# Gated experts sorted by batches through DRAM: top-2 tiles instead of all experts, up weights streamed from a register's address, inner tiles turned by TensorE

## The chip, the cores and the metric

One core of a Trainium2 chip runs the whole program in one launch. The metric is the device time of that launch in microseconds (us), lower is better. Profiles are of one execution, taken by the hardware profiler. TensorE is PE (its weight loads are PEld), VectorE is DVE, ScalarE is ACT, GpSimd is POOL, SyncE is SP.

## The reference

A stack of four layers on x (64 sequences of 64 tokens, 128 features, float32) with a context of the same size. Each layer adds two parts to x, each scaled by the tanh of a gate:

- layer 0: cross attention (x0); then a block that has its own attention (f0) and 8 gated experts of 256 inner columns, of which each token takes the two of the highest gate logits, weighted by their softmax
- layer 1: cross attention (x1); then a Switch block, 8 experts of 512 inner columns, one per token, with Gelu and the gate's probability as weight
- layer 2: single-head cross attention; then a layer of quantised choices
- layer 3: cross attention (x3); then a mixture of 32 small experts, 6 per token

The gated experts, where most of the change lies:

```python
topw, topi = jax.lax.top_k(rprobs, TOPK)            # TOPK = 2 of E = 8
topw = topw / jnp.sum(topw, axis=-1, keepdims=True)
wfull = zeros((T, E)).at[arange(T)[:, None], topi].set(topw)
for e in range(E):
    g = jax.nn.silu(h @ w1.T) * (h @ w3.T)          # w1, w3: 256 x 128 of expert e
    out = out + (g @ w2[e].T) * wfull[:, e:e + 1]
```

## The kernel before, in words

The program is a list of nine parts (`k.program`), run one after the other on all engines: `Attention` x0, `Attention` f0, `Experts` f0, `Attention` x1, `Switch`, `WholeAttention`, `Choices`, `Attention` x3, `Mixture`. Every engine waits at a part's start until the other engines have drained the last one (`enter`, `s_part`). x stays in SBUF as `k.X`, 32 tiles of 128 tokens, 128 features each; a group is 4 tiles (512 tokens), 8 groups in all. Within a part each engine has its own in-order list of work, and semaphores with counted values order them (`wait_ge`, `then_inc`).

`Experts` f0 is dense. For each group and each of the 8 experts, `up` makes four products of 128 x 512, each of three TensorE passes over rounded high and low parts (`product`, L118 to L120). ACT applies Silu (L1090), DVE multiplies (L1142), `down` runs 8 matmuls into a 128 x 512 bank (L1051) and DVE adds the result, weighted by the token's weight or zero, to X (L1120). Routing (`Route`: statistics, normalising, gate logits, choice of two) of the next group is laid between the experts of this one. Six of the 8 groups run in a hardware loop.

`Attention` x1 begins with SP's loads of the context (L580), the statistics and normalising of X on DVE (`layer_stats`, L589; L418), and on PE the keys (L258), then the transposes of xn (L238). POOL builds blocked keys (L555) and the rstd of each group (L601).

`Switch` sorts the tokens by their one expert. It computes logits of all tiles, then slots (`slots`), then POOL scatters 32 tiles of normalised rows to `sorted_dram` (L1503, one indirect DMA each). SP loads them back in chunks. Then 39 tiles of one expert each: `turn` (L1272), `up` with the token tile as the stationary operand and 512 columns of weights streamed at a register's address (L1277), a bias sum on DVE (L1455), Gelu on ACT (L1348), four transposes (L1284), a copy (L1353), four down matmuls (L1292), a sum on DVE (L1461). SP stores the results, and POOL gathers them back by slot, 32 indirect DMAs (L1508), and DVE adds them to X (L1468).

`WholeAttention` runs its 8 groups in hardware loops on PE, ACT, DVE and POOL; on PE a 1-column matmul `pe_gate` (L625) stands ahead of two of its steps; DVE adds the result to X (L781).

`Mixture` is sorted like Switch, with 37 tiles; its results go by indirect DMA straight to the output (L2254), and ACT normalises each tile as it comes back (L1941).

`load_late(0)` on SP, behind x0's context loads, writes the blank rows of the two sorted tensors, and loads the f0 and f2 weights.

## Time and profile before

| | |
|---|---|
| time, 3 runs | median 2009.37 us (2008.95 to 2011.67) |
| the profiled execution | 2008.28 us, span 2006.4 us from first to last instruction |
| PE busy | 1604.9 us, 80% of the span |
| DVE busy | 1279.7 us, 64% |
| ACT busy | 743.6 us, 37% |
| POOL busy | 497.8 us, 25% |
| mean granted TensorE clock | 0.895 of full speed |
| chain that ended last | PE 55%, DVE 16%, issue 10%, POOL 6%, DVEq 6%, ACT 3%, DMA 2% |

Busy time counts instructions of the engine; register, semaphore and DMA-issuing instructions are not in it. The chain that ended last is followed back from the last instruction to whatever released each one. It shows the parts in order of time, and so where each begins: f0's experts at 448.1 us, x1 at 788.9, Switch at about 960, WholeAttention at 1186.4, Choices at about 1253.2.

### The profile page before, as it was taken

What the parts mean: (1) busy time and instruction counts of PE and PEld (TensorE: products, weight loads), DVE (VectorE), ACT (ScalarE), POOL (GpSimd) and SP (SyncE); (2) the same over time, 40 slices, a digit from 0 to 9 for tenths busy, and PEclk for the clock granted to TensorE, in tenths of its full rate; (3) what the DMA queues carried; (4) which work ended last, traced back from release to release, by engine and by line L of the source; (5) the groups of instructions that cost most, each with busy time, mean ns of one, the idle gap of its engine ahead of it and who ended that gap; (6) DMA issues with size and microseconds to landing.
All of it is one profiled execution on the core that took longest, in us unless ns stands there. A gap on an engine that the chain in (4) does not pass through costs nothing.

```text
span 2006.4 us, 39807 instructions
## 1 busy us (share of the span) xinstructions
PE 1604.9 (80%) x13746; PEld 1190.4 (59%) x13746; DVE 1279.7 (64%) x3472; ACT 743.6 (37%) x1317; POOL 497.8 (25%) x609
## 2 busy tenths in 40 slices
PE   5999588877999998899519626898899501999998
PEld 3666255556888886566517513455466501888887
DVE  4776477767776675787504337686778683566654
ACT  2555133442333332566115313233566101444443
POOL 3232133320000000332250141565342215111111
PEclk9999699998999998999659858799999655999999
DMA  2042000000000000022120122000000003000000
GB/s 103 12 118 94 0 1 2 1 2 1 1 0 0 0 0 11 17 77 108 67 88 27 38 57 57 1 1 11 18 17 2 10 10 118 7 10 8 9 10 8
DMA packets 36968, 56.29 MB, mean 28 GB/s; under 512 B 3382, under 2 KB 28345, under 8 KB 35648
## 3 DMA queue, kind: packets, MB, share of 16 engines
q1 hardware_dynamic: 32032, 44.79, 6.8%
q0 software_dynamic: 4768, 9.25, 1.4%
q8 instruction: 106, 1.74, 0.4%
q14 instruction: 62, 0.51, 0.1%
HBM read 38.36 MB, written 15.99 MB: 27 GB/s over the span
## 4 chain that ended last, share of the span: by engine, by line
PE 55%; DVE 16%; issue 10%; POOL 6%; DVEq 6%; ACT 3%; DMA 2%; POOLq 1%; ACTq 0%; SPq 0%
PE psum L1051 5%; PE psum L221 4%; PE psum L1896 3%; PE psum L209 3%; PE psum L197 3%; PE psum L118 3%; PE psum L120 2%; PE psum L119 2%; PE psum L1853 2%; PE psum L1852 2%; PE psum L1854 2%; PE psum L191 2%; PE psum L248 2%; DVE psum L433 2%; DVEq L432 2%
## 5 line engine op out<-in xcount | busy, mean ns | idle before, releaser
L601 POOL TENSOR_TENSOR rstd<-veps,minus_half 128x4 f32<-128x4 f32 x62 | 62.7, 1011 | 601.5 <-DVE veps L594 298.9
L431 DVE TENSOR_REDUCE top<-psum 128x16 f32<-128x1024 f32 x128 | 156.1, 1219 | 53.1 <-PE psum L197 52.7
L364 ACT ACTIVATE work<-psum 128x1024 f32<-128x1024 f32 x128 | 131.4, 1026 | 151.9 <-DVE psum L433 151.3
L555 POOL TENSOR_SCALAR work<-work,const,zero 128x512 f32<-128x512 f32 x240 | 186.5, 797 | 0.0
L357 ACT ACTIVATE work<-psum 128x512 f32<-128x512 f32 x256 | 138.8, 595 | 115.8 <-PE psum L209 115.5
L433 DVE TENSOR_TENSOR psum<-psum,top 128x1024 f32<-128x1024 f32 x128 | 157.8, 1233 | 9.9 <-issue 0.4
L221 PEld LDWEIGHTS psum<-Vblk,work 128*64 128x64 f32 x4096 | 130.2, 138 | 42.0 <-issue 22.8
L197 PE MATMUL psum<-work 64*64 64x512 f32 x1024 | 147.9, 651 | 6.1 <-issue 3.3
L209 PEld LDWEIGHTS psum<-const,work 128*128 128x128 f32 x1024 | 116.2, 143 | 60.4 <-issue 48.9
L221 PE MATMUL psum<-Vblk,work 128*64 128x64 f32 x4096 | 146.4, 224 | 5.7 <-DVE work L445 5.6
L1090 ACT ACTIVATE work<-psum 128x512 f32<-128x512 f32 x128 | 75.8, 599 | 194.9 <-PE psum L120 194.8
L209 PE MATMUL psum<-const,work 128*128 128x128 f32 x1024 | 139.1, 280 | 0.0
L1051 PEld LDWEIGHTS psum<-arena_a,work 128*128 128x128 f32 x1024 | 124.0, 192 | 5.9
L1051 PE MATMUL psum<-arena_a,work 128*128 128x128 f32 x1024 | 124.4, 275 | 0.0
L118 PE MATMUL psum<-HThigh,f_high 128*128 (+1 forms) x256 | 109.5, 428 | 17.4 <-DVE work L1142 17.4
L1142 DVE TENSOR_TENSOR work<-psum,work 128x512 f32<-128x512 f32 x128 | 85.6, 688 | 52.3 <-ACT work L1090 47.1
L2254 POOL DMA_INDIRECT out_dram<-work,arena_b x37 | 36.3, 982 | 273.9 <-DVE work L2206 264.8
L120 PE MATMUL psum<-HThigh,w_low 128*128 (+1 forms) x256 | 102.9, 402 | 0.0
L119 PE MATMUL psum<-HTlow,f_high 128*128 (+1 forms) x256 | 102.8, 402 | 0.0
L1852 PE MATMUL psum<-f_high,hx_high 128*128 (+1 forms) x259 | 99.5, 384 | 1.1 <-DVEq L112 1.1
L1853 PE MATMUL psum<-f_low,hx_high 128*128 (+1 forms) x259 | 90.6, 350 | 0.0
L1854 PE MATMUL psum<-f_high,hx_low 128*128 (+1 forms) x259 | 90.5, 349 | 0.0
(381 smaller groups left out, 3394.2 us busy)
## 6 DMA issues: line engine op xcount, KB each, us to landing
work<-ctx_t_dram SPq DMA_DIRECT2D x32, 256.0 KB, 3.1
arena_b<-f_w_dram SPq DMA_DIRECT2D x2, 2048.0 KB, 11.9
arena_a<-f_w_dram SPq DMA_DIRECT2D x2, 1984.0 KB, 20.6
arena_a<-f_w_dram SPq DMA_DIRECT2D x2, 1536.0 KB, 11.7
mixed_dram<-blank SPq DMA_DIRECT2D x3, 900.0 KB, 10.2
arena_b<-mixed_dram SPq DMA_DIRECT2D x3, 900.0 KB, 7.5
work<-f_b_dram SPq DMA_DIRECT2D x1, 2560.0 KB, 10.8
X<-x_dram SPq DMA_DIRECT2D x1, 2048.0 KB, 12.5
```

The source lines that it names most:

```text
L118: pe.matmul(out, weights[0], x[0], start=True, stop=False)
L119: pe.matmul(out, weights[0], x[1], start=False, stop=False)
L120: return pe.matmul(out, weights[1], x[0], start=False, stop=True)
L197: last = pe.matmul(k.bank[2 * (c % 2) + n][b * S:(b + 1) * S, :], k.QT[gp][rows, at:at + S], k.Kblk[gp][rows, 2 * c + b, :, :], start=not ...
L209: last = pe.transpose(k.bank[4 + half][:, p * P:(p + 1) * P], k.probs[c % 2][:, at:at + P], ident)
L221: last = pe.matmul(k.bank[6][b * S:(b + 1) * S, p * S:(p + 1) * S], k.PT[c % 2][:, p * P + b * S:p * P + (b + 1) * S], k.Vblk[gp][:, at:at ...
L357: act.activation(k.PT[c % 2][:, half * GT:(half + 1) * GT], k.bank[4 + half][:, :], ACT.Copy).then_inc(s["PT"], 1)
L431: dve.tensor_reduce(top, sc, AX_X, ALU.max)
L433: dve.tensor_tensor(sc, sc, top.unsqueeze(2).broadcast_to([P, H, S]), ALU.subtract).then_inc(s["shifted"], 1)
L555: last = pool.tensor_scalar(k.Kblk[gp][:, :, h, :], src, CONST(k.const, "head")[:, h:h + 1], k.zero[:, 0:1], ALU.mult, ALU.add)
L1051: last = pe.matmul(k.bank[4 + e % 2][:, c * P:(c + 1) * P], k.hid[e % 2][:, f, c * P:(c + 1) * P], self.down_w[:, e, f, :], start=(f == 0) ...
L1852: pe.matmul(out, x[0], k.w3_parts[0][:, bass.ds(at, cols)], start=True, stop=False)
```

## The change

**Experts f0** (class `Gated` in place of `Route` and `Experts`). The 32 tiles are routed in 4 batches of 8. Each batch: statistics on DVE, power on POOL, normalising on ACT, transposes and gate logits on PE, the choice of two and their weights on DVE, and places by matmuls with tables of ones. Each expert has a region of 4096 rows of 576 bytes in DRAM (`region_dram`: x, 8 weights, 8 row numbers), so a batch can be scattered as soon as its own places are known: 16 indirect DMAs per batch on POOL, 64 in all. When all have landed, SP loads 71 tiles (2 x 32 + 7) one by one, each at a row taken from a register, 8 buffers deep. Each tile belongs to one expert: one transpose, one float32 up matmul of 512 columns at a register's address, Silu, product, two transposes, two down matmuls, a scaling by the token's weight, and an indirect DMA to `parts_dram` (first and second choice in separate halves). The three-pass products with split weights are gone.

**x1.** The two halves of `parts_dram` are added to X by accumulating DMAs on POOL, two per group; the second waits for the first, and DVE's statistics of a group wait for the second.

**Switch.** The scattered rows hold raw x with rstd, shift, share and row number (528 bytes); POOL copies x into them. Per tile ACT normalises, PE transposes, DVE copies the turned tile and the 512 columns of up weights to a fixed buffer; up is four matmuls with the weights stationary and the token tile streamed, so the inner tile comes out turned; Gelu is four operations with a bias column. The result, x + share * y, goes by indirect DMA to `next_dram` at once. Store, gathers and final sums are gone.

**WholeAttention.** X is loaded from `next_dram` by groups; its hardware loops are unrolled on PE, ACT, DVE and POOL, and `pe_gate` is gone.

**Late loads.** SP also writes zeros to the regions, 17 DMAs, 18.9 MB (computed from the shapes). The diff, cut:

```diff
+            if self.kind == "x1" and n < GROUPS:
+                dve.wait_ge(s[f"both{n}"], past[f"both{n}"] + 16)
...
+        def bring(i, g):
+
+            if self.kind != "x1" or g >= GROUPS:
+                return
+            if i == 1:
+                pool.wait_ge(s[f"half{g}"], past[f"half{g}"] + 16)
+            at = slice(g * TPG, (g + 1) * TPG)
+            pool.dma_start(k.X[:, at, :], k.parts_dram[i, :, at, :], accum_op=ALU.add).then_inc(s[f"{('half', 'both')[i]}{g}"], 16)
...
+            for g in range(3):
+                bring(0, g)
+            for g in range(2):
+                bring(1, g)
...
+            bring(0, g + 3)
+            bring(1, g + 2)
...
-            pe_gate(pe, k)
...
+        def bring(g):
+            at = slice(g * TPG, (g + 1) * TPG)
+            sp.dma_start(k.X[:, at, :], k.x_dram[:, at, :]).then_inc(s[f"got{g}"], 16)
...
+    BATCH, RING, READ, BACK = 8, 3, 8, 6
...
+        def turn(j):
+            i = j % self.READ
+            pe.wait_ge(s[f"in{i}"], past[f"in{i}"] + 16 * (j // self.READ + 1))
+            at_least(pe, s["xT"], j - 1, past["xT"])
+            pe.transpose(k.bank[j % 2][:, 0:P], self.sorted(j, "x"), ident).then_inc(s["xTp"], 1)
+
+        def up(j, e):
+            pe.wait_ge(s["xT"], past["xT"] + j + 1)
+            at_least(pe, s["hid"], j - 1, past["hid"])
+            pe.matmul(k.bank[2 + j % 2], self.at(f"xT{j % 2}"), k.arena_a[:, bass.ds(e * 2 * F0, 2 * F0)],
+                      start=True, stop=True).then_inc(s["up"], 1)
+
+        def turn_inner(j):
+            pe.wait_ge(s["hid"], past["hid"] + j + 1)
+            at_least(pe, s["hidT"], j - 1, past["hidT"])
+            for f in range(F0 // P):
+                last = pe.transpose(k.bank[4 + j % 2][:, f * P:(f + 1) * P], self.at(f"hid{j % 2}")[:, f * P:(f + 1) * P],
+                                    ident)
+            last.then_inc(s["pT"], 1)
+
+        def down(j, e):
+            pe.wait_ge(s["hidT"], past["hidT"] + j + 1)
+            at_least(pe, s["Y"], j - 1, past["Y"])
+            for f in range(F0 // P):
+                last = pe.matmul(k.bank[6 + j % 2][:, 0:P], self.at(f"hidT{j % 2}")[:, f * P:(f + 1) * P],
+                                 down_w[:, bass.ds(e * F0 + f * P, P)], start=(f == 0), stop=(f == F0 // P - 1))
+            last.then_inc(s["y"], 1)
...
+        for j in range(PAIR_TILES + 3):
+            if j < PAIR_TILES:
+                owner[j] = pe.value_load(self.owner(j), min_val=0, max_val=E0 - 1)
+                turn(j)
+            if 1 <= j <= PAIR_TILES:
+                up(j - 1, owner[j - 1])
+            if 2 <= j <= PAIR_TILES + 1:
+                turn_inner(j - 2)
+            if j >= 3:
+                down(j - 3, owner[j - 3])
...
+            for c in range(self.BATCH):
+                last = act.activation(self.rows(b)[:, c, 0:D], k.XH[:, b * self.BATCH + c, :], ACT.Copy,
+                                      scale=self.batch("rstd", b)[:, c:c + 1])
+            last.then_inc(s["g_rows"], 1)
...
+        for j in range(PAIR_TILES + 2):
+            if j < PAIR_TILES:
+                turned(j)
+            if j >= 2:
+                turned_inner(j - 2)
+            if 1 <= j <= PAIR_TILES:
+                silu(j - 1)
...
+        def hidden(j):
+            dve.wait_ge(s["silu"], past["silu"] + j + 1)
+            at_least(dve, s["pT"], j - 1, past["pT"])
+            dve.tensor_tensor(self.at(f"hid{j % 2}"), k.bank[2 + j % 2][:, F0:2 * F0], self.at(f"silu{j % 2}"), ALU.mult)\
+                .then_inc(s["hid"], 1)
+
+        def result(j):
+            e = dve.value_load(self.owner(j), min_val=0, max_val=E0 - 1)
+            i = j % self.BACK
+            dve.wait_ge(s["y"], past["y"] + j + 1)
+            if j >= self.BACK:
+                dve.wait_ge(s[f"back{i}"], past[f"back{i}"] + 16 * (j // self.BACK))
+            dve.scalar_tensor_tensor(out=self.at("row_id").bitcast(I32)[:, i:i + 1], in0=self.at("empty")[:, j:j + 1],
+                                     scalar=float(1 << 20), in1=self.sorted(j, "id")[:, bass.ds(e, 1)], op0=ALU.mult,
+                                     op1=ALU.add)
+            dve.tensor_scalar(self.at(f"out{i}"), k.bank[6 + j % 2][:, 0:P], self.sorted(j, "w")[:, bass.ds(e, 1)], None,
+                              ALU.mult)
+            dve.drain().then_inc(s["Y"], 1)
...
+        statistics(0)
+        statistics(1)
+        for b in range(self.nb):
+            choose(b)
+            if b + 2 < self.nb:
+                statistics(b + 2)
+            weigh(b)
+            place(b)
+        owners()
+        for g in range(GROUPS):
+            residual(g)
+        for j in range(PAIR_TILES + 3):
+            if 1 <= j <= PAIR_TILES:
+                hidden(j - 1)
+            if j >= 3:
+                result(j - 3)
...
+        def scatter(b, lo, hi):
+            if b == 0 and lo == 0:
+                pool.wait_ge(k.s_emptied, 16 * k.fills)
+            pool.wait_ge(s["g_rows"], past["g_rows"] + b + 1)
+            pool.wait_ge(s["g_weights"], past["g_weights"] + b + 1)
+            pool.wait_ge(s["g_slots"], past["g_slots"] + b + 1)
+            for n in range(lo, hi):
+                at = b * 2 * self.BATCH + n
+                pool.indirect_dma_start(k.region_dram, bass.IndirectOffsetOnAxis(slot[:, at:at + 1], 0),
+                                        self.rows(b)[:, n // 2, :], None).then_inc(s[f"g_sent{b % self.RING}"], 16)
+
+        rstd(0)
+        rstd(1)
+        for b in range(self.nb):
+            scatter(b, 0, self.BATCH)
+            if b + 2 < self.nb:
+                rstd(b + 2)
+            scatter(b, self.BATCH, 2 * self.BATCH)
+        for j in range(PAIR_TILES):
+            i = j % self.BACK
+            pool.wait_ge(s["Y"], past["Y"] + j + 1)
+            pool.indirect_dma_start(k.parts_rows, bass.IndirectOffsetOnAxis(self.at("row_id").bitcast(I32)[:, i:i + 1], 0),
+                                    self.at(f"out{i}"), None, bounds_check=2 * B * S - 1, oob_is_err=False)\
+                .then_inc(s[f"back{i}"], 16)
...
+        for j in range(PAIR_TILES):
+            i = j % self.READ
+            at = i * GATED_ROW
+            first = sp.value_load(self.at("first_row").bitcast(I32)[0:1, j:j + 1], min_val=0, max_val=E0 * REGION)
+            at_least(sp, s["Y"], j - self.READ + 1, past["Y"])
+            sp.dma_start(self.at("in")[:, at:at + GATED_ROW], k.region_dram[bass.ds(first, P), :]).then_inc(s[f"in{i}"], 16)
...
+        def up(j):
             pe.wait_ge(s["xT"], past["xT"] + j + 1)
-            at_least(pe, s["biased"], j - 1, past["biased"])
-            pe.matmul(k.bank[2 + j % 2][:, :], self.at(f"xT{j % 2}"), up_w[:, bass.ds(e * F1, F1)],
-                      start=True, stop=True).then_inc(s["up"], 1)
-
-        def turn_hidden(j):
+            pe.wait_ge(s["fetched"], past["fetched"] + j + 1)
+            at_least(pe, s["hid"], j - 1, past["hid"])
+            for f in range(F1 // P):
+                last = pe.matmul(k.bank[2 + j % 2][:, f * P:(f + 1) * P], self.at(f"up{j % 2}")[:, f * P:(f + 1) * P],
+                                 self.at(f"xT{j % 2}"), start=True, stop=True)
+            last.then_inc(s["up"], 1)
+
+        def down(j, e):
             pe.wait_ge(s["hid"], past["hid"] + j + 1)
-            at_least(pe, s["hidT"], j - 1, past["hidT"])
-            for f in range(F1 // P):
-                last = pe.transpose(k.bank[4 + j % 2][:, f * P:(f + 1) * P],
-                                    self.at(f"hid{j % 2}")[:, f * P:(f + 1) * P], ident)
-            last.then_inc(s["pT"], 1)
...
+        def normalise(j):
+            i = j // self.CHUNK
+            if j % self.CHUNK == 0:
+                act.wait_ge(s[f"in{i}"], past[f"in{i}"] + 16)
+            at_least(act, s["xTp"], j - 1, past["xTp"])
+            act.activation(self.at(f"sx{j % 2}"), self.sorted(j, "x"), ACT.Identity, bias=self.sorted(j, "shift"),
+                           scale=self.sorted(j, "rstd")).then_inc(s["sxn"], 1)
...
+        def gelu(j, e):
+            act.wait_ge(s["up"], past["up"] + j + 1)
             at_least(act, s["y"], j - 1, past["y"])
+            for f in range(F1 // P):
+                at = slice(f * P, (f + 1) * P)
+                last = act.activation(self.at(f"hid{j % 2}")[:, at], k.bank[2 + j % 2][:, at], ACT.Gelu_apprx_tanh,
+                                      bias=self.at("b1")[:, bass.ds(e * (F1 // P) + f, 1)])
+            last.then_inc(s["hid"], 1)
...
+        def turned(j):
+            dve.wait_ge(s["xTp"], past["xTp"] + j + 1)
+            dve.tensor_copy(self.at(f"xT{j % 2}"), k.bank[j % 2][:, 0:P]).then_inc(s["xT"], 1)
...
+            at_least(dve, s["up"], j - 1, past["up"])
+            dve.tensor_copy(self.at(f"up{j % 2}"), k.arena_b[:, bass.ds(e * F1, F1)]).then_inc(s["fetched"], 1)
...
-        def add(t):
-            if t % 8 == 0:
-                dve.wait_ge(s[f"back{t // 8}"], past[f"back{t // 8}"] + 8 * 16)
-            x = k.X[:, t, :]
-            dve.scalar_tensor_tensor(out=x, in0=self.rows(t), scalar=self.at("share")[:, t:t + 1], in1=x,
-                                     op0=ALU.mult, op1=ALU.add)
+            dve.tensor_tensor(self.at(f"pre{j % 2}")[:, 0:D], k.bank[6 + j % 2][:, 0:P], self.at("b2")[:, bass.ds(e * D, D)],
+                              ALU.add)
+            dve.drain()
+            i = j % self.RING
+            if j >= self.RING:
+                dve.wait_ge(s[f"back{i}"], past[f"back{i}"] + 16 * (j // self.RING))
+            dve.scalar_tensor_tensor(out=self.at(f"result{i}"), in0=self.at(f"pre{j % 2}")[:, 0:D],
+                                     scalar=self.sorted(j, "share"), in1=self.sorted(j, "x"), op0=ALU.mult, op1=ALU.add)\
+                .then_inc(s["Y"], 1)
...
+            pool.tensor_copy(self.rows()[:, at, 0:D], k.X[:, at, :]).then_inc(s["f1_raw"], 1)
...
-            pool.indirect_dma_start(self.rows(t), None, k.results_dram, bass.IndirectOffsetOnAxis(slot[:, t:t + 1], 0))\
-                .then_inc(s[f"back{t // 8}"], 16)
+        for j in range(SLOT_TILES):
+            i = j % self.RING
+            pool.wait_ge(s["Y"], past["Y"] + j + 1)
+            pool.indirect_dma_start(k.x_rows, bass.IndirectOffsetOnAxis(self.sorted(j, "id").bitcast(I32), 0),
+                                    self.at(f"result{i}"), None, bounds_check=B * S - 1, oob_is_err=False)\
+                .then_inc(s[f"back{i}"], 16)
...
+            for a in range(0, E0 * REGION + P, half):
+                b = min(a + half, E0 * REGION + P)
+                sp.dma_start(self.region_dram[a:b, :].rearrange("(j p) d -> p j d", p=P),
+                             zeros.broadcast_to([P, (b - a) // P, GATED_ROW])).then_inc(self.s_emptied, 16)
```

## Rows read from the trace of the kernel before

**Rows 1.** Windows (start:end, length, then busy us of each engine, granted clock, DMA share, GB/s).

```profile
core 0: us, PE busy (x) PEld busy (x) DVE busy (x) ACT busy (x) POOL busy (x), PEclk, DMA share, GB/s
131.00:165.00 34.00, 34.00 (x408) 22.52 (x403) 25.77 (x56) 18.65 (x28) 8.21 (x11) 1.00 0.94 302
448.10:788.90 340.80, 316.21 (x1888) 276.44 (x1888) 240.49 (x849) 102.23 (x159) 8.20 (x8) 0.97 0.00 0
788.90:960.00 171.10, 148.07 (x1952) 96.91 (x1952) 126.46 (x268) 96.22 (x145) 56.57 (x77) 0.94 0.16 62
...
1039.00:1137.50 98.50, 92.99 (x585) 70.08 (x585) 38.37 (x78) 51.87 (x118) 0.00 (x0) 0.96 0.16 47
1137.50:1186.40 48.90, 0.00 (x0) 0.00 (x0) 8.76 (x32) 0.00 (x0) 30.29 (x32) 0.52 0.20 55
1186.40:1253.20 66.80, 45.63 (x384) 25.42 (x384) 47.05 (x200) 24.60 (x43) 9.11 (x9) 0.86 0.23 63
```

**Rows 2.** Chain in order of time, one tile of Switch (start, length, what).

```profile
1072.21 0.86 PE psum L1277 x2
1073.07 0.44 PE psum L1284 x4
1073.51 0.89 PE psum L1292 x8
```

**Rows 3.** Two lines of ACT in Mixture: count, duration ns min/median/max, first and last.

```profile
L1951 ACT ACTIVATE work<-psum x37: 377/377/378, 1699.6 to 1987.1; 128x256 f32<-128x256 f32 x37
...
L1941 ACT ACTIVATE work<-arena_b x37: 480/489/493, 1695.0 to 1974.7; 128x128 f32<-128x128 f32 x37
```

**Rows 4.** Timeline, DVE in the Switch loop (start, length, operation, idle before).

```profile
1084.73 0.69 DVE L1455 TENSOR_TENSOR work<-psum,work 128x512 f32<-128x512 f32 x1 [0.68 <-PE psum L1277]
```

**Rows 5.** Lines of POOL: two scatters (one with its landing) and a copy.

```profile
L1503 POOL DMA_INDIRECT sorted_dram<-work x32: 954/958/1213, 997.4 to 1036.8; - x32
...
DMA to landing us min/median/max: 2.2/2.2/2.5
...
L2254 POOL DMA_INDIRECT out_dram<-work,arena_b x37: 980/981/995, 1715.0 to 1997.8; - x37
...
L2243 POOL COPY arena_b<-X x8: 605/606/617, 1572.4 to 1589.8; 128x512 f32<-128x512 f32 x8
```

**Rows 6.** Chain in order of time, end of Switch's loop and start of its gathers.

```profile
1137.15 0.30 DVE work L1461
...
1140.60 0.74 issue
```

**Rows 7.** Page, DMA issues: count, KB each, median us from issue to landing.

```profile
work<-ctx_t_dram SPq DMA_DIRECT2D x32, 256.0 KB, 3.1
```

**Rows 8.** Timeline, start of Mixture.

```profile
1566.21 0.33 SPq L2263 DMA_DIRECT2D work<-sort_dram  x1
...
1569.62 0.87 DVE L1986 BATCH_NORM_STATS2 bn<-X 128x6 f32<-128x128 f32 x4 [3.48 <-DMA work<-sort_dram]
```

**Rows 9.** Timeline, start of the experts part.

```profile
448.37 0.87 DVE L879 BATCH_NORM_STATS2 bn<-arena_b 128x6 f32<-128x128 f32 x4
449.32 0.38 DVE L882 BATCH_NORM_AGGREGATE mv<-bn 128x2 f32<-128x6 f32 x4
...
450.32 0.42 DVE L107 TENSOR_SCALAR work<-arena_a 128x512 int32<-128x512 int32 x1
...
455.08 1.87 PE L852 MATMUL psum<-att_w,hT 128*128 128x8 f32 x8 [0.84 <-ACT hT L863]
```

**Rows 10.** Page, costliest groups: two of POOL (count, busy, mean ns).

```profile
L601 POOL TENSOR_TENSOR rstd<-veps,minus_half 128x4 f32<-128x4 f32 x62 | 62.7, 1011 | 601.5 <-DVE veps L594 298.9
...
L555 POOL TENSOR_SCALAR work<-work,const,zero 128x512 f32<-128x512 f32 x240 | 186.5, 797 | 0.0
```

**Rows 11.** Timeline, x1's first transposes.

```profile
795.06 1.09 PE L238 MATMUL psum<-const,xn 128*128 128x128 f32 x4 [0.93 <-ACT work L342]
```

**Rows 12.** Timeline, a group's sum in WholeAttention.

```profile
1240.66 1.13 DVE L781 SCALAR_TENSOR_TENSOR X<-psum,rsum,X 128x128 f32 x4 [0.28 <-issue]
```

More of the change, by code:

```diff
@@ L164, in __init__ @@
             | {n: TILES for n in ("scores", "shifted", "exp", "pv", "attn")} | {n: 2 * TILES for n in ("pT", "PT")}
-            | {n: 0 if self.rope else 8 * GROUPS for n in ("ctx0", "ctx1")})
+            | {n: 0 if self.rope else 8 * GROUPS for n in ("ctx0", "ctx1")}
+            | {f"{n}{g}": 16 * (kind == "x1") for n in ("half", "both") for g in range(GROUPS)})
         if self.rope:
@@ new lines, in choose, with weigh @@
+            token = self.table("token")[:, b * self.BATCH:(b + 1) * self.BATCH].unsqueeze(2).broadcast_to(self.eight)
+            dve.scalar_tensor_tensor(out=self.column(b, "id"), in0=marks[:, :, 1, :], scalar=float(B * S), in1=token,
+                                     op0=ALU.mult, op1=ALU.add)
+        def weigh(b):
+            share, ex = self.at("share").rearrange("p (c i) -> p c i", i=2), self.batch("ex", b)
+            dve.wait_ge(s["exp"], past["exp"] + b + 1)
+            dve.tensor_scalar(self.at("whole1"), ex, 1.0, None, ALU.add)
@@ new lines, in residual @@
+        def residual(g):
+            at = slice(g * TPG, (g + 1) * TPG)
+            dve.scalar_tensor_tensor(out=k.X[:, at, :], in0=k.XH[:, at, :], scalar=k.gates[:, 4:5], in1=k.X[:, at, :],
+                                     op0=ALU.mult, op1=ALU.add)
+        dve.wait_ge(s["g_tables"], past["g_tables"] + 16)
+        dve.tensor_scalar(self.earlier(0), self.table("region"), 1.0 / P, None, ALU.mult)
+        statistics(0)
+        statistics(1)
+        for b in range(self.nb):
+            choose(b)
[3 more added lines that the diff above has]
+            place(b)
@@ new lines, in gated_constants @@
+def gated_constants():
+    c = np.zeros((P, GATED_W.width), np.float32)
+    row = np.arange(P)
+    GATED_W(c, "before")[:] = row[:, None] < row[None]
+    GATED_W(c, "ones")[:] = 1.0
+    GATED_W(c, "first")[:] = E0 - np.arange(E0)[None]
+    GATED_W(c, "region")[:] = REGION * np.arange(E0)[None]
+    GATED_W(c, "start")[:] = np.arange(PAIR_TILES)[None] * P
+    GATED_W(c, "number")[:] = np.arange(E0)[None]
+    GATED_W(c, "line")[:] = np.arange(PAIR_TILES)[None] * P + row[:, None]
+    GATED_W(c, "token")[:] = row[:, None] * TILES + np.arange(TILES)[None]
+    return c
@@ new lines @@
+PAIR_TILES = 2 * TILES + E0 - 1
+GATED_COLS = Columns([("x", D), ("w", E0), ("id", E0)])
+GATED_ROW = GATED_COLS.width
+GATED_W = Columns([("before", P), ("ones", P), ("first", E0), ("region", E0), ("start", PAIR_TILES), ("number", E0),
+                   ("line", PAIR_TILES), ("token", TILES)])
+GATED_BUF = Columns([("rows", 3 * 8 * GATED_ROW), ("in", 8 * GATED_ROW), ("hT", 2 * GT), ("tables", GATED_W.width)]
+                    + [(f"{n}{i}", F0) for n in ("silu", "hid", "hidT") for i in range(2)]
+                    + [(f"xT{i}", P) for i in range(2)] + [(f"out{i}", D) for i in range(6)]
+                    + [("marks", 2 * 8 * 2 * E0), ("each", 8 * 2 * E0), ("ranked", 8 * 2 * E0), ("past_end", PAIR_TILES * E0)]
+                    + [(n, 8 * E0) for n in ("a", "lower", "both0", "both1")]
+                    + [(n, TILES) for n in ("rstd", "ex", "best0", "best1")] + [("slot", 2 * TILES), ("row_id", 6)]
+                    + [(n, 16) for n in ("mv", "share", "place")] + [(n, 8) for n in ("peak", "whole1")]
+                    + [(n, E0) for n in ("earlier0", "earlier1", "sum", "count", "whole", "padded", "ends", "base", "real_end",
+                                         "skip")]
+                    + [(n, PAIR_TILES) for n in ("owned", "owner", "first_row", "empty")])
```

727 lines of the change are left out of this document (333 added, 394 removed).

## The prediction

> **What bounds the kernel now.** I read the page first (80% TensorE busy, 55% of the chain of work on PE), then the chain in order of time to cut the program into its nine parts, then the windows of the parts that the diff touches. [rows 1] are those windows. The reader should see four different limits. In the experts part (448.1 to 788.9, 340.8 us) PE is busy 316 of 341 us at a granted clock of 0.97: PE sets the end. In the third attention (x1, 171.1 us) PE is again the longest. The Switch part is a chain of pieces: routing and then 32 scatters on POOL, up to 1039, the tile loop on PE (93 of 98.5 us), and a piece of 48.9 us in which PE does nothing. WholeAttention (66.8 us) has DVE at 47 us busy plus its waits for POOL. Everything else (the attentions x0 and f0, Choices, x3, Mixture) is the same code in both kernels. The sum is made against the profiled execution, 2008.3 us with a span of 2006.4; the median of the runs shown is 1.1 us above it.
>
> **Experts part.** Before, every token goes through all 8 experts. After, each token goes through 2: 71 tiles of 128 rows, sorted through DRAM. So a stage bound by PE becomes a chain of routing, scattering and a shorter tile loop.
>
> *The tile loop, by PE.* The old Switch loop has nearly the same tile step, so it prices it. In the chain one tile of it takes 2.30 us: the up matmul of 512 moving columns 0.86, four transposes 0.44, four down matmuls 0.89, one transpose 0.11 (the rest between 1073.51+0.89 and the next 0.86) [rows 2]. It already reads weights at an address taken from a register, and PE has no gap there, so I cost the register load at nothing; its cover is PE's queue of matmuls. The new experts' tile has one turn 0.11, one up of 512 columns 0.86, two inner transposes 0.22 and two down matmuls 0.44: 1.63 us. The bound from above is a loop of dependences. After up(j) ends comes one period until turn_inner(j); in it lie two inner transposes (0.22), the pipeline's delay to ACT (about 0.16), ACT's copy and Silu of 256 columns (0.38 each, overlapping by 0.11) and DVE's product of 256 columns (about 0.42, between 0.30 for 128 and 0.69 for 512 columns), plus two hand-overs: about 1.6 us [rows 3, 4, 6]. It just fits; I take 1.68 and keep 1.63 and 1.9 as ends. POOL scatters one result per tile: 1.26 us when it queues them without waiting (32 starts within 39.4 us, of which each works 0.96), but a scatter that starts from a wait needs about 0.8 more ahead of it, 1.8 in all [rows 5, 6]. It falls behind until its waits are already met, so it should follow at 1.68; if not, 1.8 is the pace (+8.5 us). SP loads each tile with a register's address; the trace shows no such load on SP, only 3.1 us from issue to landing for 256 KB [rows 7]. Eight buffers lie ahead, so it costs nothing under 1.68 us of issue per tile. Loop: 71 x 1.68 = 119.3, 3 for the low clock at its start, 3.3 for the last stages: 125.6 us.
>
> *Routing until the first scatter.* The part opens with a wait for its tables, as Mixture does: 3.4 us from SP's issue to DVE's first operation [rows 8]. Statistics of 8 tiles: 2 x (0.87 + 0.38 + 0.2 of drains) and two small operations, 3.4 [rows 9]. Power on POOL 1.0 [rows 10]. ACT normalises 8 tiles from SBUF at 0.49 each, overlapping a little [rows 3]: 3.5. Eight transposes at the low clock 2 x 1.09 = 2.2 [rows 11], two ACT copies of 512 columns at about 0.65 (256 take 0.38), 1.3, eight gate matmuls 2 x 1.87 = 3.7 [rows 9]. Choosing is 12 dependent small operations at 0.28 (a bn_stats is a quarter of 0.87, a 128-column operation 0.30 [rows 6, 9]): 3.4. Then 13 more small ones (3.6) and the statistics of batch 2 (3.4) stand in DVE's order ahead of the slots, and POOL's 0.8. Sum 29.7 us. Later batches need about 11 us of DVE against 20 us of scatters, so they are covered.
>
> *Scatters.* 64 instead of the dense form's none: 64 x 1.26 = 80.6, two powers between them 2.1, and the last one lands 2.2 after its issue instead of 1.26: 83.7 us [rows 5, 10]. DVE works during them. The nearest row with a busy DVE is the scatter in Mixture's loop, 0.98 against 0.96 with DVE idle [rows 5]: no cost. The bound from above is POOL's tensor_scalar beside a busy DVE, 0.80 on average, against 0.61 for its copy of as many columns [rows 5, 10]; the same third on a scatter would be 0.3 each, +19 us. The Trainium skill, SBUF — State Buffer, "Who interferes with whom", says that a VectorE copy or tensor_scalar in a two-port mode locks GpSimd out of the port with which it writes descriptors, for the whole instruction. By that rule each scatter could wait for one such operation. I side with the row, since most of DVE's operations here are products and reductions.
>
> *Ends.* All 64 must have landed before SP loads the first tile (3.3 us), and after the last tile come its product 0.6, 0.8 of POOL's start, 2.3 of landing and 0.3: 4.0 [rows 5, 6]. Experts part: 29.7 + 83.7 + 3.3 + 125.6 + 4.0 = 246.3 us against 340.8: **-94.5**.
>
> *The fill.* 18.9 MB of zeros go out behind the other late loads. In 131 to 165 the queue moved 302 GB/s [rows 1]; at that rate it takes 63 us, at a third of it 190, and it is wanted at 478. PE was busy for all 34.0 us of that earlier burst, so it took nothing from x0. Zero; its cover is the whole f0 attention.
>
> **x1's start.** The residual now comes back by 16 accumulating transfers on POOL. DVE's first statistics wait for two that depend on each other. POOL: 0.8 to start, three issues at 1.26, the first has landed by then or soon after (2.5 us or more), 0.8 again, then 3 to 4 us for the second: both0 about 9.4 us after the part starts, in place of at once. Normalising follows 3.6 us later, at +13. Before, the transposes started at 795.06, 6.2 us in, because they also waited for the context and its keys [rows 11]. **+7**; ends +3 (transfers as quick as a scatter) and +15 (each accumulation twice the plain transfer's 3.1). Later groups: two more issues, 2.5 us on a POOL that is busy 57 of 171 us [rows 1], issued a body ahead: no cost.
>
> **Switch.** Routing: xn becomes a single buffer, +0.1 per group, 0.7 in all. POOL's copy of the rows (0.61 each) lies beside DVE's statistics and normalising of a group, which take longer. Scatters 32 x 1.26 as before. Rows grow from 512 to 528 bytes: +0.3 on the first load. ACT now normalises each tile: +0.5 at the start.
> Loop: four transposes (0.44) go; up is four matmuls of 128 columns, 0.22 each as the down ones are, so 0.89 for 0.86. PE's tile is 0.11 + 0.89 + 0.89 = 1.89. The other engines come close. DVE: product 0.30, drain, scaled sum 0.35, register load, copy of 512 columns 0.42 [rows 9], copy of 128 columns 0.25, about 1.6. ACT: 0.49 and four Gelus at 0.25 to 0.36, 1.5 to 1.9. The loop y(j-2) -> keep -> fetch -> up(j+1) -> down(j) holds about 3.5 us plus a register load in two periods, 1.76 to 1.95 each. I take 1.95; ends 1.89 and 2.30. 39 x (2.30 - 1.95) = 13.7 won.
> End: before, from the last product (1137.15) through the store, 32 gathers and sums to the end of the part at 1186.4 are 49.2 us [rows 1, 6]. Store, gathers and sums go; what is left is the scaled sum 0.45, POOL's start 0.8, a landing 2.3 to 2.7, and 0.3: 4.2. **-45**. Switch: -13.7 - 45.0 + 1.5 = **-57.2**.
>
> **WholeAttention.** X comes from DRAM, and nothing starts ahead of it: +3.1 [rows 7]. Unrolled, DVE loses issue gaps of 0.2 to 0.3 ahead of each sum [rows 12] and a few hundredths on each register-addressed operation: 0.4 x 8 = -3.2. The two 1-column matmuls that go were on PE, which has 21 us of idle in the part [rows 1]. **0**, ends +3 and -6.
>
> **Sum.** 2008.3 - 94.5 + 7 - 57.2 + 0 = 1863.6, and 1.1 for the median: **1865 us**.
>
> **Rivals.**
> (A) As summed; its own range 1855 to 1882. For it: PE without gaps in [rows 2]. 0.55.
> (B) The new tile loops are not PE's. A register load and several dependent small operations per tile hold DVE, ACT, POOL or SP: 2.1 us per tile in the experts (71 x 0.42 = 30) and 2.3 in Switch (13.7 not won): 1865 + 44 = 1909. For it: the tight loops above, and the start of 0.8 in [rows 6]. Against: the same kind of step held PE at 2.30 without gaps. 0.20.
> (C) Shared resources: scatters slowed by DVE or by 576-byte rows to 1.5 us (64 x 0.24 = 15) and x1's accumulations at +15: 1888. 0.13.
> (D) Cheaper: 1.63 and 1.89 per tile (-6), x1 +3 (-4), unrolling -6 more: 1849. 0.10.
> (E) Slower than before: if the experts' pipeline does not overlap and a tile takes its chain. Break-even is 144 us over 71 tiles: 1.68 + 2.0 = 3.7 us per tile, and a tile's whole chain is about 5 us. It would need the register-addressed loads on SP to run one by one at 3.7 us, in reach since a transfer takes 3.1 from issue to landing [rows 7]; eight buffers and asynchronous issue speak against it: 2010 or more. 0.02.
> That the change does not do what it says (still all experts for all tokens) the code excludes: 71 tiles are fixed in it.
>
> **Numbers.** The range reaches from D to just short of B's value: 1848 to 1905. About 0.2% (4 us) is what a measurement of this kernel tells from no change; only E reaches it: faster 0.98, within 0.005, slower 0.015.
>
> **What the next profile would show.** PE at 71 up matmuls of 512 columns, 1.68 us apart; first scatter about 30 us into the part and 64 of them at 1.26; experts part near 246 us; x1's first transposes 13 us in and the rest of it as before; Switch tiles 1.95 apart and 4 us from the last product to the next part. Wrong if: tile periods above 1.8 with PE idle and DVE, POOL or SP named as releaser; scatters longer than 1.3; or x1 starting 15 us late.

## The result, and the profile after

The changed kernel takes 1906.62 us (median of 4, 1906.43 to 1908.8), the kernel before 2009.16 in the same comparison: ratio 0.949, 95% interval 0.948 to 0.951. It is faster by 102.5 us. The forecast was 1865, range 1848 to 1905, so the sign was right and the size missed by 41.6 us, just outside the range. The profiled execution took 1908.8 us, span 1906.5, mean granted clock 0.863.

The chain in order of time again gives the part starts: experts 449.0, x1 724.0, Switch 904.1, WholeAttention 1083.6, Choices 1151.9. Against the same parts before:

| part | before | after | change | forecast |
|---|---|---|---|---|
| experts f0 | 340.8 | 274.9 | -65.9 | -94.5 |
| x1 | 170.6 | 180.1 | +9.5 | +7 |
| Switch | 226.9 | 179.5 | -47.4 | -57.2 |
| WholeAttention | 66.2 | 68.3 | +2.1 | 0 |
| all else | 1201.9 | 1203.6 | +1.7 | 0 |

Windows of the profile after, columns as in [rows 1]: the experts' scatters and tile loop, a stretch inside that loop, and Switch's loop.

```profile
core 0: us, PE busy (x) PEld busy (x) DVE busy (x) ACT busy (x) POOL busy (x), PEclk, DMA share, GB/s
...
477.00:563.00 86.00, 22.97 (x107) 22.59 (x106) 31.62 (x120) 7.83 (x23) 65.45 (x66) 0.50 0.16 55
567.00:715.00 148.00, 139.37 (x638) 85.31 (x638) 64.56 (x213) 71.47 (x213) 69.40 (x71) 0.97 0.23 64
600.00:690.00 90.00, 88.70 (x412) 54.68 (x411) 41.74 (x138) 45.16 (x137) 44.83 (x46) 1.00 0.25 70
...
989.00:1075.00 86.00, 81.90 (x663) 78.02 (x663) 49.20 (x155) 61.03 (x196) 37.35 (x38) 0.96 0.18 48
```

In the stretch 600 to 690 PE looks full, 88.7 of 90 us at full clock, yet the chain of one experts' tile shows more time than its matmuls need:

```profile
628.50 0.22 PE psum L958 x2
628.72 0.45 PE psum L966 x4
629.16 0.23 PE psum L946
629.39 1.06 PE psum L951 x2
```

The up matmul (L951; a float32 matmul stands in the profile as two records, a transpose as one) has 1.06 where one of the same size had 0.86 in [rows 2], and the single transpose (L946) 0.23 where it needs 0.11. The 71 result scatters leave 136.7 us for 70 steps, 1.95 us per tile against the 1.68 forecast. The busy column hides this, since gaps shorter than a modelled end are covered: the mean of one record of L951 is 0.64 us in this stretch, against 0.59 in a stretch of a run without these gaps (600 to 680 in the first experiment). The Trainium skill, Perfetto Trace Analysis, "Tensor Engine Instruction (MATMUL, LD_WEIGHTS)", says that the end of a matmul in a profile is computed from its size and not observed; the trace agrees, as two records of 0.59 us each stand in 0.86 us of the chain. The way to see the gaps is the distance between starts.

The second thing that nobody forecast is at the end of the part. Chain from the last result scatter's issue to x1's first transposes:

```profile
713.17 2.08 DMA parts_dram<-work
...
715.45 8.49 POOLq L2448
723.94 0.59 issue
724.53 5.07 DMA X<-parts_dram
729.60 0.28 issue
729.89 4.79 DMA X<-parts_dram
...
734.77 0.29 DVE bn L607
...
737.52 2.58 DVE xn L421 x4
...
740.14 1.13 PE psum L239 x4
```

Everything has landed at 715.3; then POOL's drain, the instruction that signals the end of the part, takes 8.49 us. Switch ends in the same way:

```profile
1075.45 2.13 DMA next_dram<-work
...
1077.75 5.86 POOLq L2448
...
1083.62 2.94 DMA X<-next_dram
```

### The profile page after: what moved, and what is told of

The parts are those of the page before. It is cut to its first block, busy times and chain, and to the rows that moved or that the text cites. A ratio compares the mean times of both kernels' runs of the same rounds, so it can differ in the third digit from the quotient of the medians.

```text
span 1906.5 us, 38460 instructions
## 1 busy us (share of the span) xinstructions
PE 1455.8 (76%) x12713; PEld 1045.2 (55%) x12713; DVE 1153.6 (61%) x3085; ACT 736.3 (39%) x1494; POOL 654.4 (34%) x771
## 4 chain that ended last, share of the span: by engine, by line
PE 52%; DVE 17%; POOL 9%; issue 8%; DVEq 6%; ACT 3%; DMA 3%; POOLq 1%; SPq 0%; ACTq 0%
PE psum L951 4%; PE psum L222 4%; PE psum L210 3%; PE psum L2028 3%; PE psum L198 3%; PE psum L1985 3%; PE psum L192 3%; PE psum L1986 3%; PE psum L1984 3%; PE psum L249 2%; POOL region_dram L1245 2%; DVE psum L436 2%; DVEq L435 2%; PE psum L1394 2%; PE psum L267 2%
## 5 line engine op out<-in xcount | busy, mean ns | idle before, releaser
L358 ACT ACTIVATE work<-psum 128x512 f32<-128x512 f32 x256 | 138.9, 595 | 115.2 <-PE psum L210 114.9
L619 POOL TENSOR_TENSOR rstd<-veps,minus_half 128x4 f32<-128x4 f32 x54 | 54.7, 1012 | 251.8 <-DVE veps L612 235.7
L555 POOL TENSOR_TENSOR gate<-gate 128x1 f32<-128x1 f32 x32 | 6.9, 216 | 278.7 <-ACT work L343 172.1
L1258 POOL DMA_INDIRECT parts_dram<-work x71 | 69.4, 978 | 82.9 <-DVEq L1200 77.2
L2087 ACT ACTIVATE work<-psum 128x512 f32<-128x512 f32 x74 | 44.2, 598 | 112.0 <-PE psum L1986 112.0
L446 DVE RECIPROCAL rsum<-psum 128x16 f32<-128x16 f32 x128 | 32.3, 253 | 80.6 <-PE psum L222 80.6
L951 PE MATMUL psum<-arena_a,work 128*128 x142 | 80.8, 652 | 0.1
L2330 DVE TENSOR_TENSOR work<-work 128x512 f32<-128x512 f32 (+1 forms) x111 | 69.5, 626 | 16.4 <-issue 1.0
L2325 DVE TENSOR_TENSOR work<-psum,arena_b 128x512 f32<-128x512 f32 x74 | 51.2, 692 | 46.5 <-PE psum L1986 46.1
```

The source lines that it names most:

```text
L358: act.activation(k.PT[c % 2][:, half * GT:(half + 1) * GT], k.bank[4 + half][:, :], ACT.Copy).then_inc(s["PT"], 1)
L951: pe.matmul(k.bank[2 + j % 2], self.at(f"xT{j % 2}"), k.arena_a[:, bass.ds(e * 2 * F0, 2 * F0)], start=True, stop=True).then_inc(s["up"], 1)
```

## The experiments

Twelve kernels ran. All stand against the kernel before; the changed kernel is 1906.6 on that scale. Tile times are the distance from the first to the last start of a line, divided by the steps between.

**1. Is it the register load on PE? (two runs)** The load leaves three entries on PE's queue, here all 71 of them (duration in ns min/median/max, first and last start):

```profile
L986 PEldq TENSOR_LOAD <-work x71: 296/301/486, 537.4 to 703.2; - x71
L986 PEldq FUSED_REGOPS  x71: 146/151/165, 537.9 to 703.5; - x71
L986 PEldq SEQ_ASSERT  x71: 18/18/28, 538.1 to 703.8; - x71
```

That is 0.47 us per tile on PE's sequencer, while the four down matmuls queued ahead of it last 0.44.

```diff
-                owner[j] = pe.value_load(self.owner(j), min_val=0, max_val=E0 - 1)
+                owner[j] = j * E0 // PAIR_TILES
```

> Only in the experts' tile loop, PE takes the expert of a tile from a constant instead of a register loaded from memory; tiles get weights of other experts than they should, all sizes stay. Theory T1 (the register load, 0.47 us on PE's sequencer, and the register arithmetic ahead of each matmul leave gaps between matmuls): a tile falls from 1.98 to about 1.70 us, 71 x 0.28 = 20 us less, 1887. Rival T2 (the loop of dependences over ACT and DVE holds the tile: turned inner copy, Silu, product, inner transposes, 1.73 us by its rows, stretched by hand-overs): at most a few us less, 1900 or more. Rival T3 (POOL, whose scatters start 0.7 us after their release, sets the pace through its buffers): no change, 1906.

Measured: 1887.17 us, ratio 0.940 (0.937 to 0.942), 19.5 us less. A tile takes 1.66 us.

```diff
+        own(0)
         for j in range(PAIR_TILES + 3):
             if j < PAIR_TILES:
-                owner[j] = pe.value_load(self.owner(j), min_val=0, max_val=E0 - 1)
                 turn(j)
             if 1 <= j <= PAIR_TILES:
                 up(j - 1, owner[j - 1])
+            own(j + 1)
```

> The same computation as the changed kernel; PE loads the register of tile j+1 behind the up matmul of tile j-1, which keeps the array busy for 0.86 us, instead of ahead of the transpose of tile j. T1: most of the gap goes, a tile takes 1.75 to 1.80, 13 to 16 us less, about 1892. If the register arithmetic ahead of each matmul and not the load makes the gaps: under 5 us less. T2 and T3: no change, 1906.

Measured: 1886.58 us, ratio 0.940 (0.937 to 0.943), 20.0 us less. Chain of this kernel, and its scatter line (70 steps in 117.3 us, 1.68 each):

```profile
641.36 0.86 PE psum L951 x2
642.22 0.22 PE psum L958 x2
642.44 0.45 PE psum L966 x4
642.89 0.11 PE psum L946
643.00 0.86 PE psum L951 x2
```

The matmuls of one tile add to 1.64 us here, without a gap; the mean over the 70 steps is 1.68.

```profile
L1264 POOLq MOVE  x71: 29/29/39, 572.6 to 689.9; - x71
```

T1 holds, T2 and T3 fall: POOL and the loop over ACT and DVE both follow at 1.68. The load, not the register arithmetic ahead of the matmuls (which stays in the second run), made the gap, and the whole of it goes when the load stands behind an instruction of 0.86 us. Why it costs 0.27 us per tile, when 0.44 us of matmuls lie ahead of 0.47 of load, is not shown: between the two chains, of 1.96 and 1.64 us per tile, 0.12 of the difference lies at the transpose and 0.20 at the up matmul behind it.

**2. Was the load free before?** The prediction took its price, nothing, from the old Switch loop. The same edit there, in the kernel before:

> The kernel before, and in its Switch loop PE takes the expert from a constant instead of a register load (tiles get weights of other experts). If a register load is hidden wherever eight matmuls of 0.11 us lie ahead of it and shows where only four do: its tile stays at 2.30 us, 2009, no change. If it cost there too what it costs in the new experts' loop: 39 x 0.3 = 12 us less, 1997.

Measured: 2010.31 us (10 runs), ratio 1.0005 (0.9995 to 1.0014), and the tile is unchanged at 2.30 us:

```profile
1073.32 0.11 PE psum L1272
1073.43 0.86 PE psum L1277 x2
1074.29 0.44 PE psum L1284 x4
1074.73 0.89 PE psum L1292 x8
```

So the row was read rightly for its own kernel. Behind eight records of down matmuls (0.89 us) the 0.47 are covered; behind four (0.44) they are not; behind the two of an up matmul (0.86) they are again. That speaks for the time queued ahead and not for the number of instructions.

**3. What does POOL's drain cost? (three runs)** First, signal from something else:

```diff
-                pool.drain().then_inc(k.s_part, 1)
+                pool.memset(k.ended[:, n:n + 1], 0.0).then_inc(k.s_part, 1)
```

> At the end of every part POOL signals from a small fill of a column of its own instead of from a drain; computation the same. If the 8.5 us behind the experts' last landing and the 5.9 us behind Switch's are the drain itself: 7.4 + 4.7 + 4.6 (end of Mixture) + up to 1.3 = 17 to 18 us less than the changed kernel, 1889. If they are something that any later POOL instruction would wait for (its own queue of descriptors): no change, 1906, and the fill starts 5 to 8 us after the last landing.

Measured: 1898.96 us, ratio 0.945 (0.942 to 0.947), 7.7 less: between the two. Last POOL instructions of this kernel (span 1899.0):

```profile
1887.59 0.98 POOL L2386 DMA_INDIRECT out_dram<-work,arena_b  x1 [1.80 <-DVE work L2338]
1889.72 0.10 POOL L2448 MEMSET ended<- 128x1 f32 x1 [1.15 <-DMA out_dram<-work,arena_b]
```

The fill follows the landing at once, so later POOL instructions need not wait. The final signal comes at 1889.8 instead of 1906.1, 16.3 us earlier, near the expected 17 to 18. But the program then ends only at 1899.0, 9.2 us after its last recorded work; with the drain it ended 0.4 after it. The cost is put off, not gone. What closes the program has no row of its own, so that this is the same clearing is inferred.

Second, one more drain at a place where POOL waits anyhow:

```diff
             scatter(b, self.BATCH, 2 * self.BATCH)
+        pool.drain()
```

> One more POOL drain between the experts' 64 sorting scatters and the 71 result scatters, at a place where POOL waits anyhow for the first result (some 8 us). If a drain costs by the indirect transfers since the last one (71: 5.9, 69: 5.7, 135: 8.5): the middle one takes about 5.5 and is nearly hidden, the last one falls from 8.5 to 5.8, 2.7 us less, 1904. If it costs by the place in the program or by what is in flight: the last one stays at 8.5.

Measured: 1906.06 us, ratio 0.949 (0.947 to 0.951); a gain of 2.6 us does not show in it. The row answers all the same: the end of the part takes 5.85 us instead of 8.48.

```profile
L2449 POOLq DRAIN  x1: 5847/5847/5847, 714.5 to 714.5; - x1
```

The added drain and the sorting scatters ahead of it:

```profile
L1255 POOLq DRAIN  x1: 20460/20460/20460, 546.3 to 546.3; - x1
```

```profile
L1245 POOL DMA_INDIRECT region_dram<-work x64: 957/962/1210, 476.8 to 560.5; - x64
```

Its record has 20.46 us where 5.5 were expected, but it starts at 546.3, while twelve scatters have still to start. The last of them works from 560.5 to 561.4, and the drain ends at 566.8, 5.3 us later and well before the first result scatter at 575.3. So the expected 5.5 holds, counted from the end of POOL's work, and it is hidden. A drain's record has to be read in this way wherever POOL still has work.

Third, drain wherever POOL waits:

```diff
+            if j in (23, 47, 65):
+                pool.drain()
```

(the same behind tiles 13, 26, 34 of Switch and 17, 35 of Mixture, and behind each set of sorting scatters)

> POOL drains more often, at places where it waits anyway: behind each set of sorting scatters, two or three times within the tile loops of the experts, Switch and Mixture, and shortly before their ends; computation the same. If a drain costs by the indirect transfers since the last one: the ends of the experts, Switch and Mixture fall from 8.5, 5.9 and 5.7 us to 1.5 to 2 each, 14 to 15 us less, 1892, provided a drain inside the loop (some 2 to 4 us) is covered by the six and four result buffers. If the buffers do not cover them: up to 5 us of it lost, 1897. If only the first drain behind a long run is dear and any drain costs 5 us: slower, 1915.

Measured: 1889.09 us, ratio 0.940 (0.939 to 0.942), 17.5 less. The drains inside the experts' loop, inside Switch's, and the signals at the ends of the experts, Switch and Mixture (one window each):

```profile
L1263 POOLq DRAIN  x3: 3258/3341/3503, 617.8 to 700.7; - x3
L1649 POOLq DRAIN  x3: 2827/3060/3124, 1014.2 to 1056.9; - x3
...
L2457 POOLq DRAIN  x1: 452/452/452, 712.2 to 712.2; - x1
...
L2457 POOLq DRAIN  x1: 371/371/371, 1067.2 to 1067.2; - x1
...
L2457 POOLq DRAIN  x1: 126/126/126, 1886.6 to 1886.6; - x1
```

The three ends fall from 8.48, 5.85 and 5.69 to 0.45, 0.37 and 0.13. The experts' tiles stay at 1.96 us: six result buffers cover a record of 3.3, which holds the last scatter's 1.0 too. The three ends have 5, 4 and 1 scatters since the drain before. So a drain pays for POOL's transfers since the last one, and can be paid early where POOL has time.

**4. x1's start (three runs).** Order of the transfers:

```diff
-            for g in range(3):
-                bring(0, g)
-            for g in range(2):
-                bring(1, g)
+            bring(0, 0)
+            bring(1, 0)
+            for i, g in ((0, 1), (0, 2), (1, 1)):
+                bring(i, g)
```

> x1 adds the two parts of group 0 (the two accumulating transfers that its first statistics wait for) before any other group's; the order of the rest is kept, computation the same. If the transfers slow each other (three are in flight at once in the changed kernel, 5.07 and 4.79 us from issue to landing): each falls towards the 3.1 of a plain transfer of this size, 3 to 4 us less, 1903. If an accumulation takes 5 us by itself: first transposes still 16 us into the part, no change, 1906.

Measured: 1908.47 us, ratio 0.950 (0.948 to 0.952). The two take 5.12 and 5.14 us alone: they do not slow each other, and the first transposes come 16.7 us into the part.

> The changed kernel, with the eight first transfers into the residual at x1 plain writes instead of accumulations (what lay in the residual is lost). If accumulating is what makes a transfer of 256 KB take 5.1 us from issue to landing instead of 3.1: those eight fall to 3.0 to 3.5, the first transposes of x1 come 1.6 to 2 us earlier, 1904. If it is POOL's queue: they stay at 5, 1906.

Measured: 1906.72 us, ratio 0.949 (0.948 to 0.951). The page's row of the changed kernel (16 accumulating transfers, median us to landing), and this kernel's eight plain ones and eight accumulating ones:

```profile
X<-parts_dram POOLq DMA_DIRECT2D x16, 256.0 KB, 5.1
```

```profile
L570 POOL DMA_DIRECT2D X<-parts_dram x8: 538/628/636, 723.9 to 821.5; - x8
...
DMA to landing us min/median/max: 3.1/3.1/4.5
```

```profile
L572 POOL DMA_DIRECT2D X<-parts_dram x8: 893/916/1138, 728.6 to 840.2; - x8
...
DMA to landing us min/median/max: 4.3/4.5/11.4
```

A plain transfer on POOL's queue lands in 3.1 us by the median, as SP's do [rows 7], into the same tensor and from the same one. So neither POOL's queue nor the tensor makes the 5.1: accumulating does, as the first half of the expectation has it. The gain on the chain is small all the same. The one plain transfer that x1 waits for, the first, is the slow one of its eight (4.34 in the chain; the accumulation behind it takes 4.40), and the transposes come 15.1 us in instead of 16.2, where 1.6 to 2 less were expected. Why the first is slower is open.

> In x1 POOL masks the keys of group 0 (four tensor_scalar of 512 columns, 0.85 each) ahead of its power for the normalising, instead of behind it, so that they no longer run beside DVE's four normalising operations; computation the same. If those take 2.58 us in place of 1.12 because of POOL's operations beside them: they fall to 1.2 to 1.4, 1 us less in group 0 if the masking fits into POOL's wait, 1905; if it does not fit, the power comes late by up to 3 us, 1908. If it is the transfers still in flight that slow DVE: they stay at 2.6.

The edit puts `block_keys(0, 0, ...)` ahead of `layer_rstd(pool, k, 0, ...)` for x1. Measured: 1907.27 us, ratio 0.950 (0.948 to 0.951), no change by the clock. DVE's four normalising operations in the changed kernel, and in this one:

```profile
737.52 2.57 DVE L421 TENSOR_SCALAR xn<-X,mv,rstd 128x128 f32<-128x128 f32 x4 [1.16 <-POOL rstd L619]
```

```profile
733.86 1.11 DVE L421 TENSOR_SCALAR xn<-X,mv,rstd 128x128 f32<-128x128 f32 x4 [1.16 <-POOL rstd L622]
```

Beside POOL's tensor_scalar they take 2.57 us, without it 1.11, and the transposes come 14.8 us in. The Trainium skill, SBUF — State Buffer, "Who interferes with whom", has VectorE's tensor_scalar in a two-port mode and GpSimd exclude each other for a whole instruction; the trace agrees that the two get in each other's way, by 1.46 us for four of DVE's, and does not show for how long one shuts the other out. The x1 part is 1.2 us shorter in the trace (178.9 for 180.1), less than the measurement resolves.

**5. Switch's loop (two runs).** Its tile takes 2.02 us against 1.89 of matmuls.

> In Switch's tile loop alone PE loads the register of the next tile behind the up matmuls instead of ahead of the transpose; computation the same. If the register load on PE is what keeps a tile at 2.03 us instead of the 1.89 of its matmuls: 1.90 to 1.93, 39 x 0.12 = 5 us less, 1902. If it is the loop of dependences over DVE's fetched weights and sums (32.5 us of POOL waits for the sum, 12.7 of the fetch for PE): no change, 1906. The eight down matmuls ahead of the load (0.89 us) would hide a load of 0.47, which speaks for the latter.

> In Switch's loop DVE loads the register of the next tile right behind its copies for this one, instead of between the scaled sum of one tile and the weight copy of the next; computation the same. Theory: the loop is down, product with bias, scaled sum, register load (0.42 us of DVE's issue), weight copy, turned copy, up matmuls; it fits twice into neither 1.89 nor less, so the load is what makes 2.02 of 1.89. Then a tile falls to 1.90 to 1.93 and the time by 39 x 0.11 = 4 us, 1902. Rival: POOL's scatters or ACT's four Gelus hold the tile (their waits are the longest named): no change, 1906.

```diff
-                owner[j] = fetch(j)
+                fetch(j, owner[j])
                 turned(j)
+                own(j + 1)
```

(in DVE's loop; `own` holds the register load.) Measured: 1907.55 us for PE's load moved, ratio 0.949 (0.948 to 0.951), no change; 1905.07 for DVE's, ratio 0.948 (0.947 to 0.950), 1.5 less where 4 were expected; the tile times say more than so small a difference. The result scatters of the changed kernel, of PE's load moved, of DVE's load moved, and of both (next experiment), 38 steps each:

```profile
L1641 POOLq MOVE  x39: 29/29/29, 997.8 to 1074.7; - x39
```

```profile
L1647 POOLq MOVE  x39: 29/29/29, 999.3 to 1077.2; - x39
```

```profile
L1645 POOLq MOVE  x39: 29/29/29, 998.0 to 1071.5; - x39
```

```profile
L1664 POOLq MOVE  x39: 29/29/29, 970.5 to 1042.3; - x39
```

2.02, 2.05, 1.93 and 1.89 us per tile. In this loop the first limit was DVE's load, with the gap of 0.42 us that it left between scaled sum and weight copy. With it moved, 0.04 per tile are left, and they go only where PE's load is moved too (that kernel also has more drains, so the 0.04 are not shown to be the load's). PE's load alone was worth nothing.

**6. All together.**

> All the edits that keep the computation together: register loads behind the up matmuls in the experts and in Switch, DVE's load early in Switch, keys masked ahead of x1's first power, and POOL's drains where it waits. If the gains add up (20 + 17.5 + 4 + 1 from 1906.6): 1864, about the 1865 once forecast. If the drains inside the experts' loop are no longer covered at 1.68 us per tile (they were at 1.96): up to 5 us of it lost, 1869.

Measured: 1865.88 us (5 runs, 1864.2 to 1867.0), ratio 0.929 (0.9275 to 0.930) to the kernel before: 40.7 us faster than the changed kernel. The parts are now 248.9 us (experts), 179.1 (x1) and 169.1 (Switch), where the forecast had 246.3, 178 and 169.7. The experts' tiles stay at 1.68 with the drains inside.

## Why the prediction missed

**Tile loop of the experts: failed.** The step is "it already reads weights at an address taken from a register, and PE has no gap there, so I cost the register load at nothing; its cover is PE's queue of matmuls". The cover was named but not measured against the new loop: 0.44 us of matmuls for a load of 0.47 and the hand-over to the next transpose. It cost 0.27 us per tile, 19 us in all, as the first two runs show. With it gone a tile takes the 1.68 that the sum took (1.66 without the load at all), and PE's matmuls without gaps set that pace: the loop of dependences and POOL fit in. Rival B had a register load as a cause, but on DVE, ACT, POOL or SP, and at 2.1 us; that is what held Switch, on DVE.

**Ends of the sorted parts: failed.** The step is the "0.3" that closes both sums, "2.3 of landing and 0.3: 4.0" for the experts and 4.2 for Switch; no row stood behind it. What ends the part is POOL's drain, 8.5 and 5.9 us: 8.2 and 5.6 of the 45 missed. The trace before had the price twice, at the end of Mixture and at the end of Switch, where the drain ends 5.3 us behind the work of the last gather (1181.1 to 1186.4):

```profile
L2316 POOLq DRAIN  x1: 5697/5697/5697, 1999.9 to 1999.9; - x1
```

```profile
1180.13 0.94 POOL L1508 DMA_INDIRECT work<-results_dram,work  x1 [0.30 <-issue]
```

```profile
1166.10 20.28 POOLq L2316
```

**Routing, scatters, first load: right, with errors that cancel in part.** First scatter 28.4 us in (29.7), scatters 85.8 (83.7), the first tile 4.0 behind them (3.3). POOL's power on 8 columns takes 1.65, not 1.0. The scatters run at a median 0.958 us (mean 0.970) beside a busy DVE, as in [rows 5] with DVE idle; the bound of +19 and rival C fell. DVE is busy 31.6 of these 86 us. The most that it does to the scatters is seen at 540 to 545, beside its eight sums of 512 columns (L1205): four of them work 1.02 to 1.11 us instead of 0.96. What the prediction cited against this row, the lock by a copy or a tensor_scalar, was hardly put to the test, as DVE's casts and tensor_scalars here last under 0.4 us.

**The fill: right.** x0 and f0 end 0.9 us later than before (449.0 for 448.1), within what one execution differs from another.

**x1's start: right mechanism, one term too small.** Transposes come 16.2 us in instead of 13. The two chained transfers take 5.07 and 4.79, where 2.5 and 3 to 4 were put. Experiment 4 has the price of an accumulating transfer, 5.1 by the median against 3.1 for a plain one, though the first of the chain fell by 0.7 only when it was plain. And the 1.5 us of normalising beside POOL's masks were not in the sum. The part grew by 9.5, not 7.

**Switch: mechanism right, loop and end short.** Routing to first scatter takes 39.2 instead of 37.9 us, scatters 41.7 as before, the first load 4.4 instead of 4.3, the stretch to the last product 82.8 instead of 93.8 (11.0 won, 13.7 forecast), and the end from there 11.4 instead of 49.2 (37.9 won, 45 forecast). The estimate of 1.95 per tile was near for its reason, the loop over DVE with its register load, and 0.07 short.

**WholeAttention: both terms a little off.** A group takes 7.19 us instead of 7.39 (six steps between the sums), 1.6 won in eight instead of 3.2; the first sum comes 3.3 us later in the part, 2.9 of it X's first load.

The misses add to 28.6 + 2.5 + 9.8 + 2.1 + 1.7 (all else) = 44.7 us of the profiled execution. 19 of them come from one register load and 14 from drains.

**Where the numbers come near by luck.** 1906.6 is close to rival B's 1909, but more than half of the miss comes from PE's load in the experts' loop and from the drains, which B does not have. The last experiment's 1865.9 is close to the 1865 forecast in part by luck too. Against the forecast its experts are 2.6 us too long, x1 1.6 and WholeAttention 2.0, Switch 0.6 too short, 5.6 in all. The rest of the program is 3.1 shorter than before, where the forecast had 0: Mixture's drain (5.6 less) was in no term. That kernel also has two edits that the forecast did not price, the keys ahead and DVE's load early.

## What to carry to other kernels

A cost of nothing is a statement about its cover. Read the cover's length in the new order of work, not in the loop that the price came from, and put register loads behind the longest instruction of the loop. Count what an end-of-part drain on POOL has to pay for: its transfers since the last one; pay it earlier, where result buffers cover it. And judge PE's gaps by distances between starts, not by its busy share.

## What the runs showed of the chip

- A register load costs PE's sequencer 0.30 + 0.15 + 0.02 us, in both kernels; whether it costs time depends on what is queued ahead.
- POOL's drain, with nothing else left for POOL to do: 0.13 us behind 1 indirect transfer, 0.37 behind 4, 0.45 behind 5, 5.69 behind 69, 5.85 behind 71, and 5.3 behind 64 in two kernels, counted from the end of the last one's work. That is about 0.08 us for each. 135 cost 8.48, less than that rate gives. It repeats within 0.01 us in the runs that share the order of work; none of the runs shows what it does in that time.
- A drain's record also holds what POOL still has to do: those of 1.0 to 1.1 us at the ends of parts without scatters start together with a POOL operation of 1.0, and so does x1's of 2.43, which leaves 1.4 for its 16 plain or accumulating transfers.
- An indirect scatter that starts from a wait needs 0.71 us ahead of it, one in the queue 0.30; both work 0.96 to 0.98.
- A plain transfer of 256 KB issued by POOL takes 3.1 us to land by the median, as by SP; one that accumulates takes 5.1, or 4.5 where each second one is plain.
